# New unit orders and PSUM banks for a transformer layer on eight cores

## The chip, the cores and the metric

The kernel runs on one Trainium2 chip, on all 8 of its cores, in one launch. The metric is the device time of the slowest core in microseconds (us). Five engines of a core work side by side, each through a list of instructions of its own: TensorE (PE in the profile; its weight loads are PEld), VectorE (DVE), ScalarE (ACT), GpSimd (POOL), and SyncE (SP), which here issues the loads. They wait for each other by semaphores only.

## The reference

One layer: pre-norm attention and pre-norm feed-forward. Input is 4 sequences of 256 tokens, 512 wide. Weights of attention come as integer codes 0 to 15 with a scale for each 128 rows.

```python
w = (codes - 8) * repeat(scales, 128, axis=0)       # for q, k, v, o
n = layernorm(x)
q, k, v = n @ wq, n @ wk, n @ wv                    # 32 heads of q, 8 of k and v, 128 wide
q, k = rope(q), rope(k)
p = softmax(q @ k.T / sqrt(128) + causal_mask)      # 4 heads of q share one of k and v
x = x + (p @ v) @ wo
n = layernorm(x)
x = x + (silu(n @ w_gate.T) * (n @ w_up.T)) @ w_down.T   # 1792 wide
```

## The kernel before, in words

Two cores share a sequence, and each computes 128 of its 256 tokens; K and V are computed for all 256 on both. Work goes in 8 groups, numbered 0 to 7, each with 4 heads of Q and one unit of K and V. An even group g and the next share their keys: K of g is one half of the rotated pair, K of g+1 the other half.

TensorE's work is cut into units. K unit (g, u) multiplies two of the four 128-row blocks of the input by the weights of K (L1193, 4 products of 256 columns); Q unit (g, h) is one head of Q (L1206, 8 products of 128 columns); V unit (g) is fp32 (L1217); then scores(g) (L1229), transposes(g, j) (L1241), values(g) (L1250, L1251) and output(g, h) (L1267). Because the scales differ by block, the four blocks of K and Q are not summed in PSUM: ScalarE evicts the first with its scale (first_k at L411, first_q at L417), VectorE adds the other three (other_term_k at L780, three steps a group; other_terms_q at L791, six steps for two heads). Until the last is added, the unit holds its bank. GpSimd turns integer codes of K into fp16 weights (cast_k, L1006), rotates keys and queries (L1014, L1023, L1026; L1036, L1046, L1050), normalises the probabilities (L1057) and sums the outputs that ScalarE scales (L1066). ScalarE also casts weights of Q and O (L394, L402), takes the exponentials (L432) and copies PSUM to SBUF (L380). VectorE also takes the row minima of the masked scores (L804), makes the V weights (L710) and adds outputs (L727).

"Largest V scale" is a number by which the heads are divided before they become fp16: four small VectorE steps (L751 to L757), one product (L1287) that spreads it over the partitions, and three more VectorE steps (L761 to L765).

There is no scheduler at run time. The order of the units on each engine is written out by hand as lists of calls at the end of each engine's block. PSUM has 8 banks, and tables (K_BANK, Q_BANK and so on) say which bank each unit writes. A call such as after_q(0, 0) in TensorE's list waits until the unit that had the bank before is read: a new bank table therefore brings new waits with it.

ScalarE takes its functions from tables that are loaded by probe(n, function). After attention, the residual is summed on TensorE (sum_of, L1298), VectorE takes its statistics, and the feed-forward part runs in 8 chunks: gate_up (L1313, L1326), silu (L496), hidden (L853), hidden_hi (L380), hidden_lo (L861), down (L1359, L1340). Fillers (L1306) run on TensorE where it would idle before the first units and between the two parts.

## Time and profile before

| | us |
|---|---|
| median of 3 runs | 136.29 |
| lowest, highest | 136.2, 136.68 |
| the profiled execution, its own time | 137.01 |
| its span on the slowest core (core 0) | 135.2 |
| spans of the eight cores | 131.3 to 135.2 |
| busy on core 0: PE, DVE, ACT, POOL | 121.8, 101.8, 95.8, 86.7 |

The span is counted on one core from its first to its last instruction; the time of the execution also holds what lies around it, 1.8 us here. Shares of busy time are averages: the order of units matters only in the attention part, which fills the time from about 11 to 108 us on core 0. Before it stands the first norm, behind it the feed-forward part.

### The profile page before, as it was taken

How to read it: one execution, taken by the hardware profiler on the slowest of the kernel's cores; microseconds unless marked ns; L12 is line 12 of the kernel's file. 1: busy time of each engine (PE TensorE's matmuls, PEld its weight loads, DVE VectorE, ACT ScalarE, POOL GpSimd, SP SyncE). 2: the span in 40 equal slices, each digit the busy share in tenths (PEclk: the TensorE clock that was granted, in tenths of full speed). 3: DMA queues.
4: the chain of work that ended last, by engine and by line, in shares of the span. 5: the costliest groups of instructions: out<-in, count | busy, mean ns of one | idle time of the engine just before them, and what ended most of it. 6: DMA issues, size and time to landing. Idle time of an engine off the chain costs nothing.

```text
span 135.2 us, 3738 instructions; the slowest of 8 cores (131.3 to 135.2 us)
## 1 busy us (share of the span) xinstructions
PE 121.8 (90%) x1296; PEld 109.7 (81%) x1296; DVE 101.8 (75%) x353; ACT 95.8 (71%) x246; POOL 86.7 (64%) x102
## 2 busy tenths in 40 slices
PE   5939746599999999998999999999998999999991
PEld 4717634498899898987989999889988898999991
DVE  0085498986999998999999989979999964334142
ACT  2206974445889999999999989998789844554230
POOL 2013158978999999999895599968989808100000
PEclk9995995559999999999999999999999999999999
DMA  2999999999999997299981692994999970000002
GB/s 86 201 243 334 293 291 312 283 306 319 308 285 292 322 357 303 80 285 370 250 362 57 204 390 54 264 395 128 330 304 327 331 305 21 0 0 5 0 0 78
DMA packets 8801, 30.67 MB, mean 227 GB/s; under 512 B 1104, under 2 KB 2000, under 8 KB 7504
## 3 DMA queue, kind: packets, MB, share of 16 engines
q1 hardware_dynamic: 8064, 29.89, 68.8%
q10 hardware_dynamic: 720, 0.56, 1.6%
q8 instruction: 10, 0.16, 0.5%
q14 instruction: 7, 0.06, 0.1%
HBM read 30.18 MB, written 0.26 MB: 225 GB/s over the span
## 4 chain that ended last, share of the span: by engine, by line
PE 54%; POOL 18%; DVE 10%; issue 7%; DMA 5%; ACT 3%; DVEq 0%; POOLq 0%
PE ps L1313 9%; PE ps L1267 7%; PE ps L1217 6%; PE ps L1206 5%; PE ps L1359 5%; PE ps L1229 5%; DMA x_all<-x 5%; POOL prob L1057 4%; DVE raw L791 4%; POOL turn L1046 4%; PE ps L1250 4%; PE ps L1306 3%; PE ps L1241 3%; PE ps L1193 3%; POOL roped L1050 2%
## 5 line engine op out<-in xcount | busy, mean ns | idle before, releaser
L791 DVE SCALAR_TENSOR_TENSOR raw<-ps,unit_scale,raw 128x128 f32<-128x128 f32 x96 | 26.2, 341 | 0.4 <-ACT raw L417 0.4
L727 DVE SCALAR_TENSOR_TENSOR out_t<-ps,out_scale_m,out_t 128x128 f32<-128x128 f32 x88 | 24.0, 340 | 0.7 <-PE ps L1267 0.6
L1206 PE MATMUL ps<-xn_hi,wq 128*128 128x128 f16 x128 | 18.7, 231 | 2.2 <-DVE raw L791 1.5
L1206 PE MATMUL ps<-xn_lo,wq 128*128 128x128 f16 x128 | 18.7, 231 | 0.0
L1267 PE MATMUL ps<-heads_hi,wo 128*128 128x128 f16 x128 | 16.6, 219 | 0.5 <-DVE out_t L727 0.4
L1267 PE MATMUL ps<-heads_lo,wo 128*128 128x128 f16 x128 | 16.6, 219 | 0.0
L1206 PEld LDWEIGHTS ps<-xn_hi,wq 128*128 128x128 f16 x128 | 13.1, 103 | 3.9 <-DVE raw L791 2.3
L394 ACT ACTIVATE wq<-q_codes 128x1024 f16<-128x1024 int32 x15 | 15.9, 1057 | 0.0
L1217 PE MATMUL ps<-wv,xn 128*128 128x128 f32 x128 | 15.8, 278 | 0.0
L417 ACT ACTIVATE raw<-ps,unit_scale 128x128 f32<-128x128 f32 x32 | 11.7, 372 | 5.1 <-PE ps L1206 4.7
L1217 PEld LDWEIGHTS ps<-wv,xn 128*128 128x128 f32 x128 | 14.8, 192 | 0.5 <-issue 0.3
L432 ACT ACTIVATE prob<-prob,least 128x128 f32<-128x128 f32 (+1 forms) x32 | 14.2, 458 | 0.6 <-DVE least L804 0.6
L1229 PE MATMUL ps<-roped_k,roped 64*128 64x256 f32 (+1 forms) x128 | 13.7, 356 | 0.6 <-POOL roped_k L1026 0.6
L1267 PEld LDWEIGHTS ps<-heads_hi,wo 128*128 128x128 f16 x128 | 12.4, 98 | 1.6 <-issue 1.0
L780 DVE SCALAR_TENSOR_TENSOR raw_k<-ps,unit_scale,raw_k 128x256 f32<-128x256 f32 x24 | 11.5, 480 | 2.9 <-ACT raw_k L411 1.8
L1206 PEld LDWEIGHTS ps<-xn_lo,wq 128*128 128x128 f16 x128 | 13.3, 104 | 0.2
L1057 POOL TENSOR_SCALAR prob<-prob,rinv 128x128 f32<-128x128 f32 (+1 forms) x28 | 12.2, 452 | 1.9 <-DVE rinv L813 1.8
L1306 PE MATMUL ps<-out_t,ones 128*128 128x256 f32 x34 | 11.6, 505 | 1.6 <-POOL out_t L1087 1.6
L402 ACT ACTIVATE wo<-o_codes 128x1024 f16<-128x1024 int32 x12 | 12.7, 1076 | 0.0
L1267 PEld LDWEIGHTS ps<-heads_lo,wo 128*128 128x128 f16 x128 | 12.5, 98 | 0.1
L804 DVE CUSTOM_DVE_ANT_0 prob<-ps,mask 128x128 f32<-128x128 f32 (+1 forms) x32 | 9.9, 353 | 2.8 <-PE ps L1229 2.6
L1229 PEld LDWEIGHTS ps<-roped_k,roped 64*128 64x128 f32 x128 | 10.2, 204 | 2.2 <-issue 1.4
(121 smaller groups left out, 313.1 us busy)
## 6 DMA issues: line engine op xcount, KB each, us to landing
q_codes<-qc SPq DMA_DIRECT2D x16, 512.0 KB, 13.0
o_codes<-oc SPq DMA_DIRECT2D x8, 1024.0 KB, 7.5
v_codes<-vc SPq DMA_DIRECT2D x8, 512.0 KB, 13.1
k_codes<-kc SPq DMA_DIRECT2D x8, 256.0 KB, 12.1
down<-wd SPq DMA_DIRECT2D x7, 256.0 KB, 6.2
q_codes<-wg SPq DMA_DIRECT2D x1, 1792.0 KB, 13.1
up<-wu SPq DMA_DIRECT2D x1, 1792.0 KB, 18.1
x_all<-x SPq DMA_DIRECT2D x1, 256.0 KB, 6.1
```

The costliest lines, as they stand in the source:

```text
L394: act.activation(wq[g % RING][:, pair], q_codes[:, g % CODES, pair], ACT.Copy, bias=OFFSET).then_inc(q_cast, 1)
L402: act.activation(wo[n][:, pair], o_codes[n][:, pair], ACT.Copy, bias=OFFSET).then_inc(o_cast, 1)
L432: act.activation(p, p, ACT.Exp, bias=least[:, n, j, b:b + 1], scale=-1.0, accum_out=rsum[:, n, j, b:b + 1]).then_inc(s_exp, 1)
L727: dve.scalar_tensor_tensor(out=out_t[:, c, :], in0=ps[O_BANK[g][h]][:, kcols(c)], scalar=out_scale_m[:, c, HPG * g + h:HPG * g + h + 1], i ...
L791: dve.scalar_tensor_tensor(out=row, in0=halves_of(ps[Q_BANK[g][h]][:, kcols(k)]), scalar=unit_scale[:, g, 1 + h, k:k + 1], in1=row, op0=AL ...
L1057: pool.tensor_scalar(prob[n][:, j, cols], prob[n][:, j, cols], rinv[:, n, j, b:b + 1], 1.0, ALU.mult, ALU.mult).then_inc(s_nrm, 1)
L1206: mm = pe.matmul(halves_of(ps[Q_BANK[g][h]][:, kcols(k)]), wq[g % RING][:, h, k, :], halves_of(part[:, k, :])[:, :, 0:EARLY], start=part i ...
L1217: mm = pe.matmul(ps[V_BANK[g]][:, ucols(t)], xn_32[:, k, ucols(t)], wv[n][:, k, :], start=k == 0, stop=k == KT - 1)
L1229: mm = pe.matmul(ps[S_BANK[g][j]][:, cols], roped[n][rows_of(j), e, b], roped_k[p % RING][rows_of(j), e, 0:P * (b + 1)], start=e == 0, sto ...
L1267: mm = pe.matmul(halves_of(ps[O_BANK[g][h]][:, kcols(c)]), wo[n][:, h, kcols(c)], part[n][:, h // 2, :, h % 2, :], start=part is heads_hi, ...
L1306: pe.matmul(ps[bank][:, 0:SEQ], ones[:], out_t[:, 0:2].rearrange("p c t -> p (c t)"), start=True, stop=True)
L1313: mm = pe.matmul(bank[:, m * OWN:(m + 1) * OWN], w[:, CHUNK_TILES[c][m], k, :], part[:, k, :], start=k == 0 and part is xn2_hi, stop=k == ...
```

## The change

The same units with the same sizes are put in another order on all five engines, and every bank table is new (Q_BANK, V_BANK, S_BANK, T_BANK, PV_BANK, O_BANK and M_BANK as K_BANK, which the diff shows). In TensorE's list both K units of group 3 stand ahead of the Q units of group 1 (they stood behind scores(0)), and Q unit (2, 0) stands ahead of scores(0). In VectorE's list the second part of the largest V scale stands right behind the first half of Q of group 0, ahead of K of group 1. Of each list the core of the difference is shown; the rest moves one unit past a few others.

```diff
-K_BANK = [[3, 0], [3, 0], [3, 7], [6, 7], [7, 1], [7, 0], [0, 4], [7, 1]]
+K_BANK = [[7, 1], [7, 6], [2, 5], [2, 7], [2, 6], [6, 6], [5, 7], [1, 3]]
...
@@ SyncE: loads
                 load_k(2)
+                load_k(3)
+                load_q(1, 0)
+                load_q(1, 1)
                 load_table(mask[:], causal, d_mask)
-                load_q(1, 0)
-                load_k(3)
-                load_q(1, 1)
-                load_v(0)
                 load_q(2, 0)
                 load_k(4)
-                load_v(1)
+                load_v(0)
...
@@ ScalarE
-                probe(1, ACT.Exp)
+                rows_to_sbuf(0)
                 first_k(0)
+                first_q(0, 0)
+                first_q(0, 1)
+                rows_to_sbuf(1)
                 cast_q(0, 1)
...
                 first_k(2)
+                probe(1, ACT.Exp)
                 cast_q(1, 0)
+                first_k(3)
                 first_q(1, 0)
+                cast_q(1, 1)
...
@@ VectorE
                 other_terms_q(0, 0)
+                largest_v_scale_inverse()
                 terms_k(1)
-                largest_v_scale_inverse()
+                terms_k(2)
                 other_terms_q(0, 1)
-                terms_k(2)
+                terms_k(3)
                 other_terms_q(1, 0)
+                other_terms_q(1, 1)
                 v_weights(0)
...
@@ GpSimd
                 rope_even_queries(0)
+                cast_k(3)
                 rope_odd_keys(0)
                 rope_odd_queries(0)
-                cast_k(3)
+                cast_k(4)
                 rope_even_queries(1)
...
@@ TensorE, from the Q units of group 0 on (lines of after alone)
+                q_unit(0, 2)
+                largest()
+                after_rows(1)
+                k_unit(1, 1)
+                after_largest()
+                q_unit(0, 3)
+                after_q(0, 0)
+                k_unit(2, 0)
+                after_q(0, 1)
+                k_unit(2, 1)
+                after_k(2, 0)
+                k_unit(3, 0)
+                after_k(1, 0)
+                k_unit(3, 1)
+                after_k(2, 1)
+                q_unit(1, 0)
...
@@ TensorE, feed-forward part
                 gate_up(2)
-                down(0)
                 gate_up(3)
                 gate_up(4)
+                down(0)
+                down(1)
                 gate_up(5)
-                down(1)
                 down(2)
                 down(3)
                 gate_up(6)
+                gate_up(7)
                 down(4)
-                gate_up(7)
                 down(5)
```

**TensorE, from the largest V scale to the first Q unit of group 1.** Before; wk0 and wk1 are the weights of K of an even and an odd group, wq1 those of Q of group 1, and the number behind ps is the bank:

```order
L1193 MATMUL ps3<-xn_hi,wk0 128x256
L1193 MATMUL ps3<-xn_lo,wk0 128x256
L1287 MATMUL ps7<-v_diag,ones 128x128
L1193 MATMUL ps7<-xn_hi,wk0 128x256
L1193 MATMUL ps7<-xn_lo,wk0 128x256
...
L1206 MATMUL ps2<-xn_hi,wq1 128x128
L1206 MATMUL ps2<-xn_lo,wq1 128x128
```

The same stretch after the change:

```order
L1287 MATMUL ps4<-v_diag,ones 128x128
L1193 MATMUL ps6<-xn_hi,wk1 128x256
...
L1206 MATMUL ps4<-xn_hi,wq0 128x128
...
L1193 MATMUL ps2<-xn_hi,wk0 128x256
...
L1193 MATMUL ps5<-xn_hi,wk0 128x256
...
L1193 MATMUL ps2<-xn_hi,wk1 128x256
...
L1193 MATMUL ps7<-xn_hi,wk1 128x256
...
L1206 MATMUL ps5<-xn_hi,wq1 128x128
```

The product of the largest V scale now stands ahead of K of groups 1, 2 and 3, of which wk1 in banks 2 and 7 is group 3; the last Q unit of group 0 reuses its bank, 4.

**VectorE, around the inverse of the largest V scale** (L761, L763, L765; raw0 is Q of group 0, raw_k is K). The difference, with - for before:

```order
 L791 SCALAR_TENSOR_TENSOR raw<-ps,unit_scale,raw 128x2x64 x6
-L780 SCALAR_TENSOR_TENSOR raw_k<-ps,unit_scale,raw_k 128x256 x3
 L761 TENSOR_REDUCE most<-ps 128x1
 L763 TENSOR_SCALAR most_some<-most 128x1
 L765 RECIPROCAL most_inv<-most_some 128x1
+L780 SCALAR_TENSOR_TENSOR raw_k<-ps,unit_scale,raw_k 128x256 x6
 L791 SCALAR_TENSOR_TENSOR raw<-ps,unit_scale,raw 128x2x64 x6
 L780 SCALAR_TENSOR_TENSOR raw_k<-ps,unit_scale,raw_k 128x256 x3
```

The three steps of the inverse moved ahead of K of group 1, and K of group 2 moved ahead of the second half of Q of group 0.

**ScalarE, at the start** (L506 is the load of the exponential's table and its probe, L394 a cast of Q weights, L380 a copy of the norm's result). The difference:

```order
 L380 ACTIVATE xn_hi<-ps 128x4x128 x2
-L506 ACT_TABLE_LOAD
-L506 ACTIVATE table_probe<-eps_sb 128x1
-L411 ACTIVATE raw_k<-ps,unit_scale 128x256
-L394 ACTIVATE wq<-q_codes 128x1024
 L380 ACTIVATE xn<-ps 128x4x128
```

The table load left the start for a place behind K of group 2, ahead of the first cast of Q weights of group 1; the cast of the second pair of group 0 moved behind the first two Q evictions.

## Rows read from the trace of the kernel before

**Rows 1.** Spans and granted TensorE clock, two of the eight cores.

```profile
core 0: 135.2 us, clock 0.950
core 3: 131.8 us, clock 1.000
```

**Rows 2.** Core 3, timeline of PE, the first K unit: start, us, what.

```profile
11.10 0.28 PE L1193 MATMUL ps<-xn_hi,wk 128*128 128x256 f16 x1 [0.71 <-DVE xn_lo L824]
```

**Rows 3.** Core 0 by windows: PE, PEld, DVE, ACT, POOL busy, PE clock, DMA share, GB/s.

```profile
20.00:30.00 10.00, 7.20 (x52) 5.92 (x54) 8.72 (x28) 4.56 (x8) 8.52 (x7) 0.53 1.02 303
40.00:50.00 10.00, 10.00 (x111) 9.29 (x111) 9.94 (x35) 9.22 (x26) 9.86 (x14) 1.00 1.00 319
```

**Rows 4.** Core 0, waits of PE: waited for, us in total, times, longest.

```profile
PE ps L1193 <- DVE raw_k L780: 2.6, 1, 2.6
PE ps L1206 <- DVE raw L791: 1.5, 1, 1.5
PE ps L1206 <- ACT xn L380: 0.7, 1, 0.7
PE ps L1229 <- POOL roped_k L1026: 0.6, 1, 0.6
PE ps L1193 <- DVE most L761: 0.4, 1, 0.4
```

**Rows 5.** Core 0, timeline of PE: first K unit, scores(0), scores(1).

```profile
13.53 0.42 PE L1193 MATMUL ps<-xn_hi,wk 128*128 128x256 f16 x1
...
28.80 2.58 PE L1229 MATMUL ps<-roped_k,roped 64*128 64x128 f32 x16
...
35.02 1.58 PE L1229 MATMUL ps<-roped_k,roped 64*128 64x128 f32 x16
```

**Rows 6.** Core 0, pieces of the chain: start, us, what.

```profile
27.00 1.88 PE ps L1206 x16
...
63.65 0.44 PE ps L1193 x4
...
64.86 0.45 PE ps L1206 x8
```

**Rows 7.** Core 0, timeline of DVE, as Rows 5.

```profile
16.94 1.22 DVE L754 SCALAR_TENSOR_TENSOR v_size<-v_least,v_most 128x1 f32<-128x1 f32 x1
18.19 0.73 DVE L757 TENSOR_SCALAR v_diag<-ident,v_size 128x128 f32<-128x128 f32 x1
...
20.39 1.64 DVE L780 SCALAR_TENSOR_TENSOR raw_k<-ps,unit_scale,raw_k 128x256 f32<-128x256 f32 x3
22.42 0.29 DVE L761 TENSOR_REDUCE most<-ps 128x1 f32<-128x128 f32 x1 [0.39 <-PE ps L1287]
...
22.93 0.17 DVE L765 RECIPROCAL most_inv<-most_some 128x1 f32<-128x1 f32 x1
...
38.58 1.63 DVE L791 SCALAR_TENSOR_TENSOR raw<-ps,unit_scale,raw 128x128 f32<-128x128 f32 x6
...
44.32 1.42 DVE L710 SCALAR_TENSOR_TENSOR wv<-v_codes 128x512 f32<-128x512 int32 x1
```

**Rows 8.** Core 0, timeline of ACT.

```profile
12.68 1.28 ACT L506 ACT_TABLE_LOAD   x1
...
14.75 1.05 ACT L394 ACTIVATE wq<-q_codes 128x1024 f16<-128x1024 int32 x1
```

**Rows 9.** Core 0, timeline of POOL.

```profile
16.87 1.27 POOL L1014 TENSOR_TENSOR roped_k<-raw_k,rope_tk 128x512 f32<-128x512 f32 x1 [2.92 <-DVE raw_k L780]
...
42.50 1.28 POOL L1046 TENSOR_TENSOR turn<-raw,rope_tq 128x512 f32<-128x512 f32 x1
...
59.99 1.27 POOL L1026 TENSOR_TENSOR roped_k<-roped_k,turn_k 128x512 f32<-128x512 f32 x1
```

**Rows 10.** Core 0, last adds of attention on DVE, last product on PE.

```profile
104.67 3.18 DVE L727 SCALAR_TENSOR_TENSOR out_t<-ps,out_scale_m,out_t 128x128 f32<-128x128 f32 x12
...
132.17 0.28 PE L1340 MATMUL ps<-down,h_lo 128*128 128x256 f32 x1
```

More of the change, by code:

```diff
@@ L1430, in _ @@
-                after_k(4, 0)
-                k_unit(5, 0)
+                v_unit(2)
+                after_k(4, 1)
+                k_unit(5, 0)
+                after_q(2, 3)
+                transposes(0, 0)
+                after_v(2)
+                q_unit(3, 2)
+                after_v(1)
+                q_unit(3, 3)
+                after_q(2, 2)
+                transposes(0, 1)
+                after_q(2, 1)
+                q_unit(4, 0)
                 after_q(3, 1)
-                q_unit(3, 3)
@@ L1465, in _ @@
-                q_unit(5, 1)
-                after_values(0)
-                q_unit(5, 2)
+                q_unit(4, 1)
+                after_q(3, 3)
+                transposes(1, 0)
+                after_q(3, 2)
+                transposes(1, 1)
+                after_transposes(0, 0)
+                q_unit(4, 2)
+                after_scores(2, 1)
+                k_unit(5, 1)
+                after_scores(2, 0)
+                q_unit(4, 3)
+                after_transposes(0, 1)
+                values(0)
@@ L1468, in _ @@
+                after_q(4, 1)
+                values(1)
+                after_transposes(1, 1)
+                q_unit(5, 0)
+                after_transposes(1, 0)
+                q_unit(5, 1)
+                after_q(4, 0)
+                after_q(4, 3)
+                scores(3)
+                after_q(4, 2)
+                v_unit(3)
+                after_q(5, 1)
+                transposes(2, 0)
+                after_values(0)
+                output(0, 0)
                 after_scores(3, 0)
@@ L1498, in _ @@
+                after_scores(4, 1)
+                values(2)
+                after_transposes(3, 0)
+                after_transposes(3, 1)
+                scores(5)
+                after_k(6, 1)
                 output(1, 1)
-                after_transposes(3, 0)
-                values(2)
+                after_q(5, 3)
+                q_unit(6, 2)
+                after_q(6, 1)
+                q_unit(6, 3)
                 after_output(1, 0)
+                k_unit(7, 0)
+                after_scores(5, 0)
@@ L1528, in _ @@
-                after_scores(5, 1)
-                v_unit(5)
-                after_v(4)
-                output(2, 1)
-                after_values(3)
+                values(3)
+                after_transposes(4, 0)
+                transposes(4, 1)
+                after_q(6, 3)
+                output(2, 0)
+                after_output(1, 3)
+                output(2, 1)
+                after_v(4)
+                v_unit(5)
+                after_q(6, 2)
+                output(2, 2)
+                after_k(7, 1)
@@ L1567, in _ @@
[L1567 to L1573 removed]
+                output(3, 3)
+                after_q(7, 0)
+                after_transposes(5, 0)
+                scores(6)
+                after_q(7, 2)
+                output(4, 0)
+                after_values(4)
+                v_unit(6)
+                after_output(4, 0)
```

574 lines of the change are left out of this document (247 added, 327 removed), and 2 rows, old and new, of the table VECTOR_HEADS.

## The prediction

> **What bounds the kernel now.** I read the cores first. Core 0 is the slowest with 135.2 us, core 3 has 131.8 [rows 1]. The first K unit starts at 13.53 on core 0 [rows 5] and at 11.10 on core 3 [rows 2], so from there to the end it is 121.7 and 120.7 us. Most of the spread between cores is when the input arrived, which the change leaves alone; about 1 us is what the orders and the clock make of the rest. I work on core 0.
>
> Then the windows [rows 3]. From 20 to 30 us PE is busy 7.20 of 10 at a granted clock of 0.53, near the lower of its two levels, 1.2 GHz. From 40 to 50 it is at full clock, PE has no idle time, DVE is busy 9.94 and POOL 9.86. So the front starves, and behind it three engines are full together. The waits of PE say where the front starves [rows 4]: 2.6 us for K of group 1 on DVE (one bank is wanted again), 1.5 for Q of group 0, 0.7 for ScalarE's copy of the norm, 0.4 for the largest V scale: 5.2 us before scores(0), which starts at 28.80 [rows 5]. Behind that PE waits 0.6 us before scores(4), for the rotated keys of POOL, which end at 61.26 [rows 4, 9]. The chain of waits goes through POOL between 31 and 61 us and through PE from there to 101. At the end of attention DVE adds until 107.85 [rows 10], and the feed-forward part is products of PE back to back until 132.45 [rows 10].
>
> A gain must therefore come from the front, and PE, DVE and POOL must all keep it.
>
> **The change, part by part.** No instruction is added or taken away, but for how they are counted; only places and banks differ. Unit costs: K or Q unit 0.45 us at full clock and 0.94 at the low one [rows 6]; three K steps on DVE 1.64, six Q steps 1.63 [rows 7], both taken as 1.6 when they stand in a row; a cast of Q weights 1.05, a table load 1.28 [rows 8].
>
> DVE. Its list is the same up to the V scale. K(0, 1) now comes one Q unit (0.45) sooner, of which DVE can use 0.3, so v_diag ends at 18.6 instead of 18.92 [rows 7]. Then Q of group 0, first half, until 20.2; the inverse, 0.7 us (22.42 to 23.10 [rows 7]), until 20.9; K of groups 1 and 2 until 24.1; second half of Q until 25.7; K of group 3 until 27.3; first half of Q of group 1 until 28.9.
>
> PE. The wait of 2.6 goes, since K of group 2 has banks that the first Q units leave at 20.2. What is late next is the V scale: Q(0, 3) uses its bank and starts at 20.5 (before, 17.7). K(2, 0) and K(2, 1) follow until 22 or so. K(3, 0) needs the first added term of K of group 2: DVE's K steps of group 2 start at 22.5, so it starts near 23.1, and K(3, 1) ends at 24 to 25. Q(1, 0) then needs its weights. In ScalarE's list the table load and the probe stand between the last K eviction, which ends at 22.1, and this cast: 22.1 + 1.28 + 0.2 + 1.05 = 24.7. The second cast ends near 27.2, so Q(1, 2) starts there. The first cast of Q (group 0) is also later: 16.6 + 1.05 = 17.6 instead of 15.8, which costs Q(0, 2) about 1.2 us, but Q(0, 3) behind it waits until 20.5 anyway. So several waits of 0.5 to 1.7 us stand where one of 2.6 and one of 1.5 stood.
> At the low clock Q(1, 2), Q(1, 3), Q(2, 0) take 0.94 each, and scores(0) starts at 27.2 + 2.8 = 30.0, 1.2 later than before. But K(3, 0), K(3, 1) and Q(2, 0) are behind it already, 3 x 0.45 = 1.35 of later full-clock work. Net: 0.15 ahead. At full clock scores(0) starts at 28.7, net 1.45 ahead. The row that is nearest is core 0's own, at 0.53, so I lean to the low end and take **-0.25 us**.
>
> POOL. Key rotation of group pair 1 ended at 38.1; now the cast of K(4) is ahead of Q of group 1, and the same set of POOL's work ends near 37.3. Then half of that lead is lost: the second turn of Q of group 2 started at 42.50 [rows 9], and the six DVE steps that it needs ended at 40.2 (38.58 + 1.63 [rows 7]), 2.3 us of slack. In the new list three K steps and the V weights of group 2 stand ahead of them: 1.6 + 0.9 = 2.5 us. By my count they end at 42.5. POOL then turns at 42.5 as before, and what it must still do before scores(4), the same set as before, took 18.76 us (42.50 to 61.26 [rows 9]) with about 0.9 of idle and stretched steps in it. So the rotated keys come between 60.4 and 61.3, while scores(4) now has one more unit of 0.45 us ahead of it. The wait of 0.6 [rows 4] goes, mostly: **-0.55 us**.
>
> Between 61 and 101 us PE has no gap that could close. Some distances get shorter: between scores(7) and transposes(7, 0) stand 5.3 us of PE's work where 7.2 stood, between transposes(6, 1) and values(6) 0.3 where 0.8 stood. Others get longer. Cost 0, with up to 0.5 on the bad side.
>
> End of attention: adds of DVE until 107.85, unchanged in number. DVE keeps the gain only if it idles less than before; its waits for scores are shorter by what PE is ahead. 0, bounds -0.3 and +0.8.
>
> Feed-forward: PE is back to back; the new places of down(1) and gate_up(7), and the later load of silu's table, have at least one chunk of 1.8 us as cover. 0; if that cover were gone, a table load of 1.28 us would be seen.
>
> Loads: K of group 3 is 256 KB earlier and V of groups 0 to 2 later. The DMA share is about 1 until 50 us [rows 3], at 303 GB/s 256 KB is 0.86 us; V(0) lands near 24.6 by the bytes ahead of it and is wanted at 29 or later. 0.
>
> The sum is -0.25 - 0.55 = -0.8. The profiled execution took 137.01 and would take 136.2; it stood 0.72 above the median of 136.29, so the forecast for the median is **135.5 us**.
>
> **Two rules weighed.** v_size, one value a partition, took 1.22 us while POOL rotated keys from 16.87 to 18.14, and ended when that did [rows 7, 9]. The Trainium skill, Advanced Engine Details and Errata, VectorE Performance Modes, says that VectorE's second SBUF port is shared with GpSimd and that the two block each other; the trace agrees. By it the move "V scale sooner" moves only the half behind the product, as the first half still meets the same POOL step; without that stall of about 1 us Q(0, 3) would start 1 us sooner.
>
> The clock fell on core 0 to 0.53 in the window of the waits and stood at 1.00 once PE was never idle [rows 3]. The Trainium skill, TensorE: Matmul & The Clock Gate, A second HAM failure mode: psum-queue depth-cycling, says that short idle times between groups of products are enough to make the clock go up and down. By it, trading one long wait for several short ones does not keep the clock up, which would be the low-clock case of the sum; the opposite case is the third rival.
>
> **Rivals.**
> 1. *No change.* VectorE has the last word. It is busy 9.94 of 10 from 40 to 50 [rows 3], and by my count it comes to the end of Q of group 2 at 42.5, where before the same set of steps would have been done at 42.2 (44.32, less 2.1 for steps that now stand later). It is no earlier, so the end at 107.85 isn't either. Against: it waited 2.6 us for scores. Time: 136.29 + 0.3 - 0.3, about 136.3.
> 2. *Slower.* Q of group 2 comes late. The place is the stretch of VectorE before the six steps that started at 38.58. The slack of 2.3 us is used up by 2.5 us of work put ahead of it. If the low clock and the waits for Q(1, 3) and scores(0) and (1) make VectorE come 1.5 us later than I count, thus at 44.0, POOL, which is full from there on [rows 3], gives its keys at 62.7 less the 0.45 that PE did meanwhile: +1.0, so 137.3. It decides as soon as the six steps end later than 43.4. For it: POOL had no spare time until 61 us. Against: POOL's 0.9 us of slack.
> 3. *The clock stays up.* Core 3 had 1.000 over the whole span [rows 1], with a wait of 2.2 us in it. Then the front gives 1.45 and the wait 0.55: -2.0, 134.3. Against: core 3 was only 1 us faster from its first K unit on than core 0.
>
> **How the numbers follow.** Forecast 0.44, no change 0.26, slower 0.20, clock up 0.10. A difference of 0.5%, 0.68 us, is about what a measurement of this kernel can tell from no change. Of the forecast's 0.44 (own range 134.9 to 136.0) some 0.36 lie below 135.6; with the third rival faster is 0.46. Same is the rest of it, 0.08, and the first rival: 0.34. Slower is 0.20. The range for 8 in 10 runs from the third rival, 134.3, to near the second, 137.1.
>
> **What would show it.** In the changed profile: no wait of over 2 us of PE for K; Q(0, 3) behind the V scale at 20 to 21 us on a core whose first K unit starts at 13.5; a wait for the cast of Q weights of group 1; scores(0) between 28.7 and 30.0 with K of group 3 done; POOL's second turn of Q of group 2 at 42 to 43; scores(4) near 61 without a wait. The time from the first K unit to the end should be 120 to 121 us instead of 121.7. The prediction is wrong if that turn starts after 44, if PE gets new waits between 61 and 101 us, or if the clock isn't low in the front of the slowest core.

## The result and the profile after

The changed kernel takes 137.16 us (median of 16 runs, 136.29 to 138.05), the kernel before 136.46 (median of 16). The ratio is 1.0051 with a 95% interval of 1.0026 to 1.0076: the change makes the kernel slower, by half a per cent or 0.7 us. The forecast of 135.5, a gain, was wrong.

The cores of the changed kernel first, span and granted TensorE clock:

```profile
core 0: 132.4 us, clock 1.000
core 3: 131.8 us, clock 1.000
core 5: 136.3 us, clock 0.987
```

Beside [rows 1] the clock is better, most plainly on core 0 (0.950 before), and core 3 needs the same 131.8 us. But its first K unit starts 0.35 us sooner than in [rows 2]:

```profile
10.75 0.28 PE L1193 MATMUL ps<-xn_hi,wk 128*128 128x256 f16 x1 [0.71 <-DVE xn_lo L824]
```

(Timeline of PE, core 3, after: start, duration, what, the wait before it.) So from there to the end it is 121.05 us where it was 120.7. Core 0 by windows, after, columns as in [rows 3]:

```profile
20.00:30.00 10.00, 7.41 (x88) 6.25 (x89) 9.28 (x33) 6.70 (x16) 8.98 (x8) 1.00 0.99 297
...
40.00:50.00 10.00, 9.95 (x114) 8.80 (x114) 9.33 (x34) 9.33 (x24) 9.55 (x12) 1.00 1.01 333
```

From 20 to 30 us the clock is 1.00 where it was 0.53. The front is as the third rival wanted it, and no gain came of it. The waits of PE on core 3, after, as [rows 4]:

```profile
PE ps L1206 <- ACT wq L394: 1.8, 2, 1.0
...
PE ps L1193 <- POOL wk L1006: 1.4, 1, 1.4
PE ps L1217 <- DVE wv L710: 0.9, 1, 0.9
PE ps L1193 <- DVE raw_k L780: 0.8, 1, 0.8
PE ps L1206 <- DVE most L761: 0.8, 1, 0.8
...
PE ps L1229 <- POOL roped L1050: 0.7, 2, 0.5
...
PE ps L1250 <- DVE out_t L727: 0.5, 1, 0.5
PE ps L1229 <- DVE raw L791: 0.5, 2, 0.3
```

The one long wait for K is gone (2.6 on core 0 in [rows 4], 2.2 on core 3); several of 0.3 to 1.4 stand instead. Where they stand, the timeline of PE on core 3 after tells. In the program's order these are K(1, 0), Q(0, 3), K(3, 0), Q(1, 0), Q(1, 2), Q(2, 0), scores(1), V unit 1, scores(4), scores(5) and values(4):

```profile
14.08 0.27 PE L1193 MATMUL ps<-xn_hi,wk 128*128 128x256 f16 x1 [1.39 <-POOL wk L1006]
...
17.18 0.23 PE L1206 MATMUL ps<-xn_hi,wq 128*128 128x128 f16 x1 [0.83 <-DVE most L761]
...
19.52 0.28 PE L1193 MATMUL ps<-xn_hi,wk 128*128 128x256 f16 x1 [0.84 <-DVE raw_k L780]
...
21.35 0.22 PE L1206 MATMUL ps<-xn_hi,wq 128*128 128x128 f16 x1 [0.79 <-ACT wq L394]
...
23.45 0.22 PE L1206 MATMUL ps<-xn_hi,wq 128*128 128x128 f16 x1 [1.05 <-ACT wq L394]
...
25.10 0.23 PE L1206 MATMUL ps<-xn_hi,wq 128*128 128x128 f16 x1 [0.59 <-DVE raw L791]
...
30.25 1.58 PE L1229 MATMUL ps<-roped_k,roped 64*128 64x128 f32 x16 [0.19 <-POOL roped L1050]
...
34.61 2.02 PE L1217 MATMUL ps<-wv,xn 128*128 128x128 f32 x16 [0.90 <-DVE wv L710]
...
57.21 1.58 PE L1229 MATMUL ps<-roped_k,roped 64*128 64x128 f32 x16 [0.32 <-DVE raw L791]
...
63.08 1.58 PE L1229 MATMUL ps<-roped_k,roped 64*128 64x128 f32 x16 [0.50 <-POOL roped L1050]
...
77.77 0.70 PE L1250 MATMUL ps<-prob_t,v_sb 128*128 128x256 f32 x2 [0.53 <-DVE out_t L727]
```

With one more of 0.22 before the product of the largest V scale (L1287), PE's waits up to scores(0) add up to 5.7 us on this core. Before they add up to 5.8 us: the front has other waits, not less of them. Scores(1) started at 30.41 before, 19.31 us behind the first K unit, and starts 19.50 us behind it now, with one more unit of 0.45 us ahead of it. So on this core, at full clock in both kernels, PE is 0.27 us ahead there.

The last two rows lie where I had said that PE has no gap, and scores(4) stands at the start of that stretch. Core 3 by windows shows it, before and then after:

```profile
50.00:95.00 45.00, 44.59 (x520) 40.76 (x517) 42.80 (x166) 43.27 (x115) 38.83 (x47) 1.00 0.81 270
```

```profile
50.00:95.00 45.00, 43.38 (x496) 39.80 (x493) 42.19 (x165) 43.00 (x112) 38.91 (x48) 1.00 0.77 262
```

At full clock in both, PE is idle for 0.41 us of these 45 before and for 1.62 after. Here the time went.

For every core I took from the timelines when a unit ended, counted from that core's first K unit, and averaged over the eight cores:

| us behind the first K unit | before | after |
|---|---|---|
| PE up to the start of scores(1), less its products at full clock | 9.13 | 8.38 |
| up to scores(5) | 11.15 | 11.30 |
| up to scores(7) | 11.71 | 12.62 |
| up to the last product of attention | 13.22 | 14.08 |
| POOL: keys of groups 2 and 3 rotated ("keys") | 24.01 | 23.92 |
| from there to the start of scores(7) | 50.46 | 52.43 |
| POOL: queries of group 5 rotated | 52.79 | 52.97 |
| DVE: last add of attention | 93.83 | 94.67 |
| DVE's idle time until then | 7.13 | 8.42 |
| end of the program | 121.3 | 122.1 |

The first four rows hold PE's waits and also what a low clock cost it. PE is 0.75 us ahead at scores(1) and 0.9 behind at scores(7). Most of the 0.75 came with the clock: what it took between 10 and 35 us (length of a stretch times one minus its granted clock) fell from 3.8 to 1.3 us in the mean, and on core 3, where it took nothing in either kernel, the lead is 0.27. Of the lead only 0.09 arrives at POOL's keys. From these to the start of scores(7) it is 1.97 us more. The new order has 0.98 us more of PE's products ahead of scores(7), so that 0.99 us are loss, and from scores(7) on nothing more is lost.

From POOL's keys to the last add it is 70.75 us instead of 69.82. I use this number below and call it **the body**. Two things must be known of it. It is a mean over the cores, and single cores stand out: in the changed kernel six cores have 70.51 to 70.57, core 7 has 71.11 and core 5, the slowest, 71.68; before, six have 69.57 to 69.76, cores 3 and 4 have 70.46 and 70.27. On core 5 PE stood still in the middle of scores(7) for 0.66 us, with nothing that it waited for in the profile ("issue"):

```profile
89.01 1.14 PE L1229 MATMUL ps<-roped_k,roped 64*128 64x128 f32 x11
90.82 0.91 PE L1229 MATMUL ps<-roped_k,roped 64*128 64x256 f32 x5 [0.66 <-issue]
```

By the median core the body is 69.68 before and 70.54 after. And it starts at POOL's keys: a kernel whose keys come later can have a shorter body and end no sooner.

### The profile page after: what moved, and what is told of

It reads as the page before. It is cut to its first block, busy times and chain, and to the rows that moved or that the text cites. A ratio compares the mean times of both kernels' runs of the same rounds, so it can differ in the third digit from the quotient of the medians.

```text
span 136.3 us, 3738 instructions; the slowest of 8 cores (131.6 to 136.3 us)
## 1 busy us (share of the span) xinstructions
PE 118.2 (87%) x1296; PEld 105.3 (77%) x1296; DVE 102.1 (75%) x353; ACT 95.8 (70%) x246; POOL 86.6 (64%) x102
## 4 chain that ended last, share of the span: by engine, by line
PE 33%; POOL 25%; DVE 20%; issue 9%; ACT 5%; DMA 4%; DVEq 0%; POOLq 0%; ACTq 0%
PE ps L1313 9%; POOL turn L1046 6%; DVE raw L791 5%; PE ps L1359 5%; POOL roped L1036 5%; POOL prob L1057 4%; DMA x_all<-x 4%; PE ps L1229 4%; PE ps L1267 4%; DVE out_t L727 3%; DVE raw_k L780 3%; PE ps L1217 3%; POOL roped L1050 2%; ACT x_all L459 2%; POOL out_t_pool L1066 2%
## 5 line engine op out<-in xcount | busy, mean ns | idle before, releaser
L1206 PE MATMUL ps<-xn_hi,wq 128*128 128x128 f16 x128 | 17.1, 222 | 4.4 <-ACT wq L394 3.3
L1206 PEld LDWEIGHTS ps<-xn_hi,wq 128*128 128x128 f16 x128 | 12.5, 99 | 6.7 <-DVE raw_k L780 2.4
L1206 PE MATMUL ps<-xn_lo,wq 128*128 128x128 f16 x128 | 17.0, 222 | 0.0
L417 ACT ACTIVATE raw<-ps,unit_scale 128x128 f32<-128x128 f32 x32 | 11.2, 375 | 7.9 <-PE ps L1206 7.7
L394 ACT ACTIVATE wq<-q_codes 128x1024 f16<-128x1024 int32 x15 | 15.9, 1066 | 0.0
L1229 PE MATMUL ps<-roped_k,roped 64*128 64x256 f32 (+1 forms) x128 | 13.1, 338 | 1.8 <-POOL roped L1050 0.7
L1057 POOL TENSOR_SCALAR prob<-prob,rinv 128x128 f32<-128x128 f32 (+1 forms) x28 | 11.4, 424 | 3.6 <-DVE rinv L813 3.4
L1206 PEld LDWEIGHTS ps<-xn_lo,wq 128*128 128x128 f16 x128 | 12.7, 99 | 0.1
L1046 POOL TENSOR_TENSOR turn<-raw,rope_tq 128x512 f32<-128x512 f32 x8 | 11.1, 1390 | 2.4 <-DVE raw L791 2.4
L1229 PEld LDWEIGHTS ps<-roped_k,roped 64*128 64x128 f32 x128 | 9.5, 187 | 3.4 <-issue 1.9
```

The lines of the kernel that those rows point to most:

```text
L394: act.activation(wq[g % RING][:, pair], q_codes[:, g % CODES, pair], ACT.Copy, bias=OFFSET).then_inc(q_cast, 1)
L1046: pool.tensor_tensor(turn[:], raw[n][:, 1:2].broadcast_to([P, 2, TILES, PAIRS, EARLY]), rope_tq[:, 1].unsqueeze(3).broadcast_to([P, 2, TIL ...
L1057: pool.tensor_scalar(prob[n][:, j, cols], prob[n][:, j, cols], rinv[:, n, j, b:b + 1], 1.0, ALU.mult, ALU.mult).then_inc(s_nrm, 1)
L1206: mm = pe.matmul(halves_of(ps[Q_BANK[g][h]][:, kcols(k)]), wq[g % RING][:, h, k, :], halves_of(part[:, k, :])[:, :, 0:EARLY], start=part i ...
L1229: mm = pe.matmul(ps[S_BANK[g][j]][:, cols], roped[n][rows_of(j), e, b], roped_k[p % RING][rows_of(j), e, 0:P * (b + 1)], start=e == 0, sto ...
```

## Experiments

Ratios are to the kernel before, from 3 or 5 rounds, with the 95% interval. The groups of experiments ran on different chips, each beside the kernel before but not beside the kernel after, so that differences of 0.3% between them say little. "Body" and "keys" are as above, from one profiled execution each. "After" with an edit is the changed kernel with that edit alone.

**1. The new waits one by one.** Three units were moved on their own and then together. Scores(5) behind a later Q unit on PE:

```diff
 PE, after
                 after_transposes(3, 1)
-                scores(5)
                 after_k(6, 1)
                 output(1, 1)
                 after_q(5, 3)
                 q_unit(6, 2)
+                scores(5)
```

> The kernel after with one edit: on TensorE scores(5) stands behind output(1, 1) and Q unit (6, 2) instead of ahead of them, so that 42.7 us of TensorE's work stand ahead of it as in the kernel before, not 41.8. In the kernel after scores(5) waited 0.78 us for GpSimd's rotated queries, in the kernel before 0.1. Theory A (GpSimd's list, full from 20 to 64 us, sets when scores(5) can start, and the new order gave TensorE less work to do meanwhile): the wait falls to 0.1 or so, and the time falls by up to 0.8 us, to 136.4 (ratio to before about 1.000). Rival B (VectorE, which is full in the same stretch, sets what comes next): the wait goes, but the waits between scores(5) and scores(6) grow by as much, and the time stays at 137.1 (ratio 1.005).

Measured: 1.0101 (1.0071 to 1.0130), body 71.00, so no gain, as against theory A. The wait did not go, it moved to output(1, 1), which needs a bank that the K steps of group 6 hold. PE, core 3, of this kernel:

```profile
62.77 0.22 PE L1267 MATMUL ps<-heads_hi,wo 128*128 128x128 f16 x1 [0.45 <-DVE raw_k L780]
...
63.76 1.58 PE L1229 MATMUL ps<-roped_k,roped 64*128 64x128 f32 x16
```

V weights of group 6 behind an add, and V weights of group 1 ahead of a maximum, on DVE:

```diff
 DVE, after, second kernel
-                v_weights(6)
                 add_output(2, 3)
                 inverse_sums(5)
                 add_output(3, 0)
+                v_weights(6)
 DVE, after, third kernel
                 maxima(0, 1)
+                v_weights(1)
                 maxima(1, 0)
                 other_term_k(4, 1)
-                v_weights(1)
```

> The kernel after with one edit on VectorE: V weights of group 6 stand behind add_output(2, 3), inverse_sums(5) and add_output(3, 0) instead of ahead of them. values(4) waited 0.70 us for add_output(2, 3), whose bank it takes. Theory (a new bank conflict costs PE 0.7 us, and nothing behind it gives that back): the wait goes, time down 0.5 to 0.7 us, to about 136.5 (ratio 1.000 to 1.001). Rival (VectorE has one full list, so that something else is late by as much, V unit (6) above all): time unchanged at 137.1, ratio 1.005, and a wait of 0.5 us or more at V unit (6) or at scores(6).

> The kernel after with one edit on VectorE: V weights of group 1 stand ahead of the row minima of group 1, in a stretch where VectorE waits 1.2 us for scores(1) on core 3. V unit (1) waited 1.05 us for them. Theory A (GpSimd is the path from about 20 us after the start of attention on): the wait of 1.05 goes, TensorE is 1 us ahead at scores(2), but the rotated queries come no sooner, so this lead ends at scores(2) to scores(5), and the time changes by less than 0.3 us: 137.1, ratio 1.003 to 1.006. Rival (each new wait of TensorE costs its own length): time down by 1 us, to 136.1, ratio 0.998.

> The kernel after with the three edits together: scores(5) two units later on TensorE, V weights of group 6 later and of group 1 sooner on VectorE. Theory A (GpSimd up to scores(5), bank and VectorE waits behind it): scores(5) no longer waits and values(4) no longer waits: down by 1.0 to 1.4 us in all, to about 135.9, ratio 0.996, which is below the kernel before. Rival B (VectorE is full and each gap closed opens another): down by less than 0.4 us, ratio 1.002 to 1.005. Rival C (each wait counts in full): down by 2.5 us, to 134.6, ratio 0.987.

Measured: 1.0083 (1.0046 to 1.0119), body 70.66; 1.0063 (1.0032 to 1.0095), body 70.19; all three 1.0101 (1.0065 to 1.0136), body 70.45. In the second kernel the wait of values(4) is gone, and from the keys to scores(7) it is 51.93 instead of 52.43 on all cores alike. Behind it four cores keep the gain (body 70.16 to 70.43) and four lose it again (71.00 to 71.26), two of them by PE standing still in scores(7) as above. In the third the wait of V unit 1 is gone and scores(2) waits instead, PE, core 3:

```profile
44.18 1.58 PE L1229 MATMUL ps<-roped_k,roped 64*128 64x128 f32 x16 [0.86 <-DVE raw L791]
```

No single wait is the cause: none of these edits gives the time of before back. The bodies of the last three kernels did become shorter than after's, by 0.1 to 0.6 us, but the keys of the third and fourth came 0.5 to 0.7 us later.

**2. The bank tables alone.** A new plan of PSUM banks under the same orders of units, only PE's after_ waits set anew for it; once for after's orders, once for before's.

```diff
-S_BANK = [[7, 1], [5, 0], [4, 6], [3, 4], [4, 0], [3, 5], [3, 6], [1, 5]]
+S_BANK = [[2, 3], [6, 1], [4, 0], [2, 3], [6, 1], [2, 1], [2, 4], [1, 4]]
...
```

> All orders of the kernel after, but other bank tables: each unit takes the bank that, by the times measured in the kernel after, is read first, so that all but four reuses have over 0.5 us to spare (scores(4) has 0.04 and 0.24, values(0) 0.12, Q unit (4, 3) 0.54). In the kernel after ten reuses had less than 0.1 us. Theory B (the new bank tables cost the time: values(4) 0.70, scores(6) 0.34, output(7, 0) 0.43, Q(0, 3) 0.9 for the bank of the largest V scale): these waits go, TensorE's idle time from scores(1) to scores(7) falls from 4.2 to about 3.2 us, time 136.1 or so, ratio to before 0.997 to 1.000. Rival A (the orders cost it: GpSimd and VectorE give their results when they do): idle time moves to other units and the ratio stays at 1.004 to 1.007.

> All orders of the kernel before, bank tables made in the same way from its own measured times (smallest margin 0.7 us, where the kernel before has K unit (2, 0), which waits 2.8 us, and five others at zero). Theory B (banks): the wait of 2.8 us in the front goes, and most of it is a gain of 1 us or more at the end, ratio 0.990. Rival A (VectorE is full in the front, and GpSimd from 20 to 53 us behind the first K unit): the wait comes back at other units of the front or at scores(2) to scores(4), ratio 0.998 to 1.002.

Measured: 1.0043 (1.0006 to 1.0080), body 70.90; and with before's orders 1.0044 (1.0004 to 1.0084), body 70.41 instead of 69.82. (The profiled execution of the first took 137.74 us, the second longest of its 12, so its rows are read core by core here.) So other banks alone don't mend after's orders, nor do they help before's. The mean of 70.41 does not show that banks cost before's orders anything in the body: five cores have 69.56 to 70.06, about as before, and three have 71.5. These three are the ones whose granted clock was still lowest from 30 to 35 us (0.74, 0.95 and 0.88; 0.97 to 1.00 on the others), so that the clock is a rival to the banks there, and no run separates the two. In the first kernel the wait of values(4) was gone (it waited for output(2, 3)'s adds on bank 2), and PE idled 0.75 us between scores(5) and scores(6) in place of 1.23. From the keys to scores(7) it was 51.93 us instead of 52.43. The gain was lost again behind that, at one place: DVE's line that normalises the last two groups (count, shortest, median and longest in ns, first and last start). Core 3 of the changed kernel, and then of the one with new banks:

```profile
L819 DVE TENSOR_SCALAR prob<-prob,rinv x4: 277/313/347, 92.0 to 94.8; 128x128 f32<-128x128 f32 x2, 128x256 f32<-128x256 f32 x2
```

```profile
L816 DVE TENSOR_SCALAR prob<-prob,rinv x4: 271/636/1387, 92.1 to 96.2; 128x128 f32<-128x128 f32 x2, 128x256 f32<-128x256 f32 x2
```

One of these steps took 1387 ns instead of some 350. So it did on six of the eight cores; on cores 5 and 6, where it took 343 and 349, the body is 70.28 and 70.56 instead of 71.00 to 71.24. POOL's and DVE's timelines of the new-banks kernel, core 3, say what ran beside it:

```profile
90.79 1.79 POOL L1080 TENSOR_SCALAR down<-down 128x512 fp32r<-128x512 f16 x3
92.53 1.27 POOL L1063 TENSOR_TENSOR out_t_pool<-out_t_pool,x_all 128x512 f32<-128x512 f32 x1
```

```profile
92.09 1.87 DVE L816 TENSOR_SCALAR prob<-prob,rinv 128x128 f32<-128x128 f32 x2
```

DVE's pair started while POOL was still casting, ran into POOL's next add, and ended at 93.96, when that add had ended (93.80). In the changed kernel the same casts ended at 92.00, just as the pair started, and the add started 0.4 us behind them. The Trainium skill, Advanced Engine Details and Errata, VectorE Performance Modes, says that VectorE's second SBUF port is shared with GpSimd and that GpSimd's instructions and VectorE's two-port ones block each other; this trace agrees, 1.87 us for the pair beside POOL against 0.54.

**3. Those casts out of the way.** POOL's casts of down 4 to 7 go behind the last sum, with the new banks (a), in before (b; there casts 4 to 6), and in after as it is (c, the control).

```diff
                 sum_output(3)
-                cast_down(4)
-                cast_down(5)
-                cast_down(6)
                 sum_output(4)
...
-                cast_down(7)
...
                 sum_output(8)
+                cast_down(4)
+                cast_down(5)
+                cast_down(6)
+                cast_down(7)
```

> The kernel after with the new bank tables of the earlier run, and GpSimd's casts of the down weights 4 to 7 moved behind its last sum of attention, where four to six others stand already. With the new banks VectorE idled 1.3 us less behind 50 us, but the two normalisings of group 7 took 2.34 us of its time, where 1.08 do in the kernel after, and the V weights 8.05 instead of 7.42: they ran while GpSimd ran, and those of group 7 fell on its casts. Theory P (the port that the two share gives back what the banks saved): the normalisings fall to 1.1 to 1.6 us and the last add of attention comes 0.5 to 1.2 us sooner, ratio to before 0.996 to 1.001. Rival (the last add is set by TensorE's last outputs, whatever VectorE does before): ratio 1.003 to 1.006.

> The kernel before with its casts of the down weights 4 to 6 moved behind GpSimd's last sum of attention. Its normalisings of group 7 take 0.90 and 0.93 us on VectorE, where 0.54 does without GpSimd. Theory P: up to 0.8 us off VectorE's time, ratio 0.994 to 0.998. Rival: GpSimd's sums move up to their place and collide in their turn: ratio 0.999 to 1.002.

> The kernel after with the same move, as a control: its normalisings of group 7 take 0.54 us each already, so that both theories expect no gain: ratio 1.003 to 1.007, and if a sum of GpSimd comes to lie on them, up to 0.5 us more.

Measured: (a) 1.0004 (0.9971 to 1.0036), body 70.12, last add 93.91; (b) 0.9995 (0.9959 to 1.0031), body 69.91; (c) 1.0059 (1.0024 to 1.0094), body 70.52. The normalising of (a), core 3, and POOL beside it:

```profile
L816 DVE TENSOR_SCALAR prob<-prob,rinv x4: 277/312/347, 91.8 to 94.7; 128x128 f32<-128x128 f32 x2, 128x256 f32<-128x256 f32 x2
```

```profile
92.25 1.27 POOL L1063 TENSOR_TENSOR out_t_pool<-out_t_pool,x_all 128x512 f32<-128x512 f32 x1 [1.96 <-ACT x_all L456]
```

POOL now stands idle while DVE normalises. With new banks and without the collision, after's orders are level with before; either edit alone is not. The body's excess over before is 0.93 in after, 1.08 with new banks, 0.70 with the casts moved, 0.30 with both. By the median core it is 0.86, 1.33, 0.83 and 0.33: the casts alone do nothing, and with the new banks they take off 1.0. Kernels (a), (b) and (c) ran on one chip together, 12 times each. Between (a) and (c), which differ in the banks alone, the medians are 135.91 and 136.56; worked out from the single times the mean differs by 0.68 us, with a 95% interval of about 0.3 to 1.1. So it is shown that the banks cost after's orders some 0.7 us once the collision is out of the way. Up to scores(7) the profiles put 0.5 us of it on every core (51.91 from the keys in (a), 52.42 in (c)). (a) and (b) can't be told apart: 135.91 and 135.70.

Two more moves on top of (a), V weights of group 1 sooner and of group 6 later, as in the first group of experiments:

> The kernel with new bank tables and moved casts, and in VectorE's list the V weights of group 1 ahead of the row minima of group 1 (a stretch in which VectorE idles 1.2 us) and those of group 6 behind add_output(3, 0). There they took 1.6 and 1.33 us, where 0.68 does when GpSimd leaves the port. Theory P: up to 1.2 us less of VectorE's time, of which the front's half is lost again at scores(2), so that the last add comes 0.4 to 0.8 us sooner, ratio to before 0.994 to 0.999. Rival (as in the kernel after, where both moves brought nothing: the time comes back as waits of TensorE and as other collisions): ratio 0.999 to 1.004.

Measured: 1.0031 (0.9995 to 1.0067), body 69.70, but keys 0.4 us later. No gain beyond (a), and no version here beats the kernel before.

**4. What carries the middle: work cut away.** POOL's normalising of group 0 is cut to one column, in after and in before; then also DVE's six steps of Q of group 2; then, by itself, DVE's V weights of groups 3 and 6.

```diff
-                        for b, cols in enumerate(BLOCKS):
+                        for b, cols in enumerate(BLOCKS if g else [slice(0, 1), slice(P, P + 1)]):
```

```diff
+                            few = slice(0, 1 if (g, j) == (2, 1) else EARLY)
...
+                    cols = slice(0, 1 if g in (3, 6) else KT * P)
```

> The kernel after, with GpSimd's normalising of the probabilities of group 0 cut to one column each of its four steps (the rest of these probabilities stays unnormalised): 1.3 us less work for GpSimd at 27 us behind the first K unit, and nothing else. Theory A (GpSimd is the path up to scores(5)): GpSimd's rotated queries of group 5 end 1.0 to 1.3 us sooner, the wait of 0.78 at scores(5) goes; scores(4), which by its bank waits for VectorE's terms of Q of group 5, keeps its 0.4. Idle time of TensorE up to scores(5) falls by 0.7 or so. Rival (VectorE sets GpSimd's pace): GpSimd waits for VectorE instead, and the rotated queries of group 5 end less than 0.5 us sooner.

> The kernel before with the same cut in GpSimd's normalising of group 0. Theory A: its wait of 0.63 us at scores(4) for the rotated keys goes, and from there TensorE is bound by its own work: idle time up to scores(5) falls by 0.6. Rival (VectorE sets the pace): less than 0.3.

> The kernel after with two cuts: GpSimd's normalising of the probabilities of group 0 cut to one column a step (as in the run before it, where this alone moved nothing), and VectorE's six steps for the second half of Q of group 2 cut to one column of each half (both leave values wrong or unnormalised, nothing else changes). In the run with the first cut alone GpSimd was done at 27.84 us behind the first K unit, but began its next unit, the second turn of Q of group 2, only at 28.33, since VectorE's six steps ended at 28.1. Theory A+D (a tie: GpSimd and VectorE are both late there in the kernel after): with both cuts the turn starts at 27.9, and GpSimd's rotated queries of group 5 end 0.4 to 0.5 us sooner, at 52.5 instead of 52.97. Rival (something else sets GpSimd's pace): they stay at 52.9 to 53.1.

> The kernel after with two pieces of VectorE's work cut to one column: V weights of group 3 (0.7 us, at 36.3 us behind the first K unit) and of group 6 (1.3 us, at 65.4), which leaves those weights wrong. Theory D (VectorE has the last word: its work plus its idle time give the end, the last add of attention at 94.7): the last add comes 1.0 us or more sooner, ratio to before 0.995 to 0.999. Theory A (GpSimd's chain gives the end, as far as scores(5) at least): the first cut changes nothing at scores(5) (within 0.2 us), and the second gives at most the wait of 0.7 at values(4), of which the run with V weights of group 6 later gave nothing back at the end: ratio 1.003 to 1.007.

Measured, in this order: 1.0052 (1.0016 to 1.0088), body 70.60; 0.9993 (0.9958 to 1.0028), body 68.85; 1.0144 (1.0008 to 1.0279), body 71.15; 1.0027 (0.9980 to 1.0074), body 70.35.

The first is the test of the second rival's place. POOL and DVE, core 3, POOL's normalising cut in after:

```profile
38.06 0.97 POOL L1057 TENSOR_SCALAR prob<-prob,rinv 128x1 f32<-128x1 f32 x4
39.52 1.28 POOL L1046 TENSOR_TENSOR turn<-raw,rope_tq 128x512 f32<-128x512 f32 x1 [0.49 <-DVE raw L791]
```

```profile
37.81 1.63 DVE L791 SCALAR_TENSOR_TENSOR raw<-ps,unit_scale,raw 128x128 f32<-128x128 f32 x6
```

POOL was 0.5 us sooner and then waited 0.49 for DVE's six steps, which end at 39.44. So in the changed kernel POOL and DVE arrive together: the 2.3 us of slack that DVE had there are spent, to within 0.2 us, though not overdrawn. (The four steps of one column still took 0.97 us of the 1.63, so the cut is smaller than the 1.3 that I had expected.) In before the same cut brought POOL's queries of group 5 from 52.79 to 52.18 and the last add from 93.83 to 93.19. In after the queries come at 53.11 instead of 52.97 and the last add at 94.67 as without the cut: that slack was real, and the change used it up. (The timed runs of before with the cut show no gain all the same, though its profiled execution was 0.75 us shorter from the first K unit on. A difference of that size between one profile and the median of several runs is left unexplained here.) With both steps cut, POOL turned at once, but its queries of group 5 ended at 53.38, later than either theory had it: the saving was lost behind the turn. DVE and POOL, core 3, of that kernel:

```profile
48.46 1.40 DVE L710 SCALAR_TENSOR_TENSOR wv<-v_codes 128x512 f32<-128x512 int32 x1
```

```profile
52.64 1.62 POOL L1058 TENSOR_SCALAR prob<-prob,rinv 128x128 f32<-128x128 f32 x4 [0.94 <-DVE rinv L814]
```

The V weights of group 3 took 1.40 instead of 0.68, and POOL waited 0.94 for DVE's inverse. This kernel's own interval is wide, so only the rows count. In the last kernel the V weights of group 3 take 0.15 instead of 0.68 us. POOL's queries of group 5 then end at 52.23, 0.74 us sooner (0.55 counted from the keys), and the last add at 94.08, 0.59 sooner. That is more than theory A allowed at scores(5) and less than theory D wanted at the end. Together with the 1.40 just shown it speaks for DVE: in the changed kernel its work in this stretch sets when POOL delivers. The rest of the cut did not come back: V weights of group 4 took 1.82 us where they took 0.94, and the one column of group 6 took 0.79 where a column takes 0.15. It ended at 78.62, with POOL's step of two inputs beside it (78.60):

```profile
77.83 0.79 DVE L710 SCALAR_TENSOR_TENSOR wv<-v_codes 128x1 f32<-128x1 int32 x1
```

```profile
77.33 1.27 POOL L1024 TENSOR_TENSOR turn_k<-raw_k,rope_tk 128x512 f32<-128x512 f32 x1
```

**5. Halves of the two kernels joined.** The front of after (up to the products behind scores(0)) with the rest of before and the reverse; and two orders searched anew by moving units.

> Front of the change alone. On each engine the units that began before 16 us behind the first K unit in the kernel after stand first, in its order (K of group 3 ahead of Q of group 1, Q unit (2, 0) ahead of scores(0), the inverse of the largest V scale sooner), and all others follow in the order of the kernel before, loads too; the banks of the front are those of after, the others are chosen for these orders. Theory D (a lead of 0.7 us of TensorE in the front is worth nothing, since VectorE and GpSimd come to their work of 24 us at the same time in both): ratio to before 0.998 to 1.002; what makes the kernel after slower is not in this kernel. Rival F (the front's gain counts and was lost in the body only): idle time of TensorE up to scores(7) falls by 0.6, ratio 0.993 to 0.997. Rival S (the front itself makes it slower): ratio 1.004 or more.

> The change without its front. On each engine the units that began before 22 us behind the first K unit in the kernel before stand first, in its order, and all others follow in the order of the kernel after, loads too, with banks chosen for them. Theory D: the loss is in the body, whose idle times of VectorE (scores(5), scores(6), heads of group 5) and waits of TensorE come with the order: ratio to before 1.003 to 1.008. Rival S (the front makes it slower): ratio 0.998 to 1.001.

> Another order of all engines, found by moving single units of the kernel after for as long as TensorE, VectorE, GpSimd and ScalarE idle less by durations read from the traces: V units and V weights sooner, K of group 3 behind Q of group 1, the probabilities of groups 4 and 5 together, the largest V scale later. Theory D (the time is VectorE's work, about 86 us to the last add of attention, and its idle time, 7.1 in the kernel before and 8.4 in after, much of it in the first 25 us): an order with less of it is faster than both, idle time of VectorE 4 to 6 us, ratio 0.965 to 0.990. Rival (ports and loads give back what an order saves, as in the runs before): ratio 0.995 to 1.01.

> As the run before it, but moved from the kernel before and in other places: whether the gain hangs on one order. Theory D: ratio 0.970 to 0.992, idle time of VectorE less than 6.5 us. Rival: 0.995 to 1.01.

Measured: 1.0446 (1.0415 to 1.0476), 1.0350 (1.0325 to 1.0375), 1.135 (1.1319 to 1.1381) and 1.124 (1.1213 to 1.1267). All are slower than either kernel by far more than the 0.7 us in question, and they say nothing of the change: each kernel made waits of its own. (The first meets the number of rival S, not its reason.) Of the front of before with the body of after, core 3, the waits of PE:

```profile
PE ps L1203 <- DVE raw L788: 3.2, 1, 3.2
PE ps L1203 <- ACT wq L391: 2.1, 2, 1.5
```

In the two searched orders ScalarE cast weights ahead of the norm's copies, and the first K unit started only 26.6 and 24.0 us behind the start (mean over the cores), where it is 11.8 in before. So which part of the orders costs what could not be separated this way.

## Why the prediction was wrong, step by step

*Front, -0.25.* The waits came as described: none of 2 us, Q(0, 3) behind the V scale, a wait for the cast of Q(1, 0) and of Q(1, 2). One was not in the count: on core 3 K(1, 0), which now comes sooner, waited 1.39 us for POOL's cast, which had itself waited for its load ("Loads: 0"). The sum at scores(1), 0.75 us, is close to the middle of my bounds of 0.15 and 1.45, but that is luck in part. I had read the low end as the low clock's and leaned to it; the clock went up instead, although several short waits had taken the place of a long one, and most of the 0.75 is the clock's. At equal clock, on core 3, it is 0.27. The step that failed is the one that took PE's lead as the program's. POOL's keys came 0.09 sooner. From there on POOL and DVE set the pace ([rows 3], 9.86 and 9.94 of 10).

*POOL, -0.55.* "Then half of that lead is lost" was too kind: the second turn of Q of group 2 started at 28.3 us behind the first K unit where it had started at 28.4. The keys for scores(4) came early all the same, at 44.4 against 47.3 before. But scores(4) shares its bank with Q(5, 2) in the new table and waited 0.4 for DVE's steps on it, the last of which end at 47.4. The wait of 0.6 for keys was replaced by one of 0.4 for a bank. I had followed the data that scores(4) reads and not the bank that it writes.

*"Between 61 and 101 us PE has no gap that could close ... Cost 0, with up to 0.5 on the bad side."* This is the main failure. Every bank in that stretch was new and I gave it a zero. POOL's queries of group 5 came 0.18 later, and from there to the last add it is 0.66 more: scores(5) waits 0.78, values(4) 0.70, scores(6) 0.34, the last outputs 0.4 to 0.5 twice (means over the cores, reckoned from the start of one product to the start of the next and so 0.2 to 0.3 longer than in the rows; not all of it on top of before). The last add came 0.84 later, against a bound of 0.5. What the runs show in place of the zero: counted from POOL's keys, 0.99 us are lost by scores(7), and 0.5 us of that goes on every core when the banks are chosen anew.

*End of attention, 0 with bounds -0.3 and +0.8.* The term was right: from the last product of attention to the last add it is 1.94 us in both. But the condition for keeping a gain was not met: DVE idles 1.29 us more than before until the last add, and has 0.45 us less busy time.

*Feed-forward, 0.* Right: from the last product of attention to the end it is 29.4 us in both.

*The rivals.* The first (DVE has the last word) had the right engine, yet put the loss at nothing. The second had the right place, the six steps of Q of group 2: they ended 28.1 us behind the first K unit (26.0 before), short of the 29.9 from which it decides, and POOL's turn started 0.2 behind them. So its 137.3, close to the 137.16 measured, is right by luck: its condition did not occur. The third's condition was true (clock 1.000 on cores 0, 3 and 4) and its 134.3 was not: what the clock took fell by 2.5 us a core in the mean, and the program did not become faster. Of the three signs of being wrong that I had named, one came: new waits of PE between 61 and 101 us.

*What is settled.* The loss of 0.9 us lies in the body, before the feed-forward part, at full clock, and PE has lost all of it by scores(7). It is made of many small waits of PE on banks and inputs that DVE and POOL release late; it is not one wait. Some 60 to 70% of it goes with other banks, if POOL's casts are moved as well, since these otherwise collide with DVE. *Open:* the 0.3 us that remain, the part of the orders of units that makes them, why after's DVE is idle 1 us more between 20 and 50 us behind the first K unit, and why PE sometimes stands still in scores(7), which cost core 5, the slowest, some 0.9 us in the profiled execution.

## What to carry to other kernels

PE's lead was worth next to nothing at the end with two other engines over 90% full behind it. So before a front is credited, find the milestone of the engine that sets the pace (here POOL's rotated keys) and ask how much sooner that comes. Where every bank of a stretch is new, its cost isn't zero: go through each product there and write down who last held its bank and how much slack that leaves. When slack is spent on several engines at once, undoing one wait only shows the next; measure a stretch by its length between two milestones, not by its largest wait. Look at the cores one by one, too: a mean over eight can be made by two or three.

## What the runs showed of the hardware

The same DVE step, V weights of one group, takes 0.68 us by itself and up to 1.82 beside POOL. One after the other in the changed kernel, core 3:

```profile
32.79 1.68 DVE L710 SCALAR_TENSOR_TENSOR wv<-v_codes 128x512 f32<-128x512 int32 x1
...
35.40 0.75 DVE L710 SCALAR_TENSOR_TENSOR wv<-v_codes 128x512 f32<-128x512 int32 x1
```

POOL's adds and products with two inputs lay beside the first (one until 33.92, the next from 33.87 on), a cast of POOL beside the second. The step of one column above shows that this is a wait and not slower work: a column takes 0.15 us by itself and took 0.79, until POOL's step had ended. In a kernel so full these steps come to lie on each other when anything ahead moves: the one meeting in the kernel with new banks made a pair of steps 1.33 us longer.

The low clock did not cost the same everywhere. Before, core 0 gave 6.8 us to it between 10 and 35 us (reckoned as above) and took 1.0 us longer from the first K unit on than core 3, which never left full clock. After, core 1 gave 3.4 us and took 2.2 us longer than cores 0 and 3. I read this so that a slow clock is mostly hidden where PE waits for others anyway, and shows where the order has used up the slack; no run here tests it.
